# A selective scan with VectorE's and GpSimd's step loops written out

## What was changed

VectorE's and GpSimd's loops over `n` become loops of the Python program that builds the kernel, so each step has its own instructions, with constant semaphore counts and a constant column of `hlast`. On VectorE the waits for `s_last` and `s_hc` move from the head of the step to behind the first waits for `s_dBu` and `s_dA`, with `s_hc` last. TensorE's, ScalarE's and the DMA queue's loops stay.

```diff
                     @block.gpsimd
                     def _(pool):
                         pool.sem_inc(s_hc, FREE_HC)
-                        for c in range(CH):
-                            with pool.Fori(0, NS - 2 * RN + 1, 2 * RN) as n:
-                                for r in range(2):
-                                    for w in range(RN):
-                                        k = c * NS + n + (r * RN + w)
-                                        if w == 0:
-                                            pool.wait_ge(s_cb[r], (c * NS + n) * (16 // (2 * RN)) + 16)
-                                        pool.wait_ge(s_acc, k + 1 - 2 + FREE_ACC)
-                                        pool.wait_ge(s_scan, k * ND + ND + FREE_SCAN)
-                                        nc.gpsimd.tensor_tensor(hc[w][:], hst[w][:],
-                                                                cbc[r][:, w, :].unsqueeze(1)
-                                                                .to_broadcast([P, ND, BANK]), ALU.mult).then_inc(s_hc, 1)
+                        for k in range(CH * NS):
+                            g, w = divmod(k, RN)
+                            r = g % 2
+                            if w == 0:
+                                pool.wait_ge(s_cb[r], 16 * (g // 2 + 1))
+                            pool.wait_ge(s_acc, k + 1 - 2 + FREE_ACC)
+                            pool.wait_ge(s_scan, k * ND + ND + FREE_SCAN)
+                            nc.gpsimd.tensor_tensor(hc[w][:], hst[w][:], cbc[r][:, w, :].unsqueeze(1)
+                                                    .to_broadcast([P, ND, BANK]), ALU.mult).then_inc(s_hc, 1)
...
                             k = c * NS + n
-                            dve.wait_ge(s_hc, k + 1 - 2 + FREE_HC)
-                            dve.wait_ge(s_last, k + 1 - 2 + FREE_LAST)
                             for m in range(ND):
                                 f, j = divmod(m, HB)
                                 if j == 0:
                                     dve.wait_ge(s_dBu, k * NU + f + 1 + FREE_DBU)
                                 dve.wait_ge(s_dA, k * ND + m + 1)
+                                if m == 0:
+                                    dve.wait_ge(s_last, k + 1 - 2 + FREE_LAST)
+                                    dve.wait_ge(s_hc, k + 1 - 2 + FREE_HC)
                                 nc.vector.tensor_tensor_scan(hst[q][:, m, :], dA[q][:, m, :], dBu[f][:, j, :],
-                                                             hlast[:, m, ds(n, 1)], ALU.mult, ALU.add).then_inc(s_scan, 1)
+                                                             hlast[:, m, n:n + 1], ALU.mult, ALU.add).then_inc(s_scan, 1)
 
                         for c in range(CH):
-                            with dve.Fori(0, NS - 1, 2) as n:
-                                for q in range(2):
-                                    step(c, n + q, q)
+                            for n in range(NS):
+                                step(c, n, n % 2)
```

## What the kernel has to compute

```python
def step(h, inp):
    d_t, u_t, B_t, C_t = inp
    dA = jnp.exp(d_t[..., None] * A)
    dBu = (d_t * u_t)[..., None] * B_t[:, None, :]
    h = dA * h + dBu
    y = jnp.einsum('bdn,bn->bd', h, C_t)
    return (h, y)
```

## The kernel as it stood

| what | before |
|---|---|
| median of three runs | 4452.13 us (4450.41 to 4454.5) |
| profiled execution, its own time | 4454.3 us |
| profiled execution, its span | 4452.5 us |
| VectorE busy | 3424.9 us (77%) |
| GpSimd busy | 2513.8 us (56%) |
| ScalarE busy | 2771.6 us (62%) |
| TensorE matmuls busy | 3891.2 us (87%) |

### Profiler output for the unedited kernel

The page is one execution under the profiler, slowest core; times in us unless marked ns, Lnnn a source line. Parts: engine busy times, 40 slices in busy tenths (PEclk is TensorE's granted clock), DMA queues, the critical chain, the costliest instruction groups (busy, mean ns, idle before and its releaser), DMA issues. The chain is left out here.

```text
span 4452.5 us, 88652 instructions
## 1 busy us (share of the span) xinstructions
PE 3891.2 (87%) x25872; PEld 3218.8 (72%) x25872; DVE 3424.9 (77%) x3847; ACT 2771.6 (62%) x5623; POOL 2513.8 (56%) x746
## 2 busy tenths in 40 slices
PE   4699999999999855999999999998489988979999
PEld 2288988989898623899888898986355555446666
DVE  6799999999999576999999999994744444772222
ACT  3699999999999326999999999993200023021111
POOL 1189999999999421999999999993100000010000
PEclk7699999999999976999999999999589999969999
DMA  2022222222212201222222222222100000010000
GB/s 78 29 56 53 52 54 55 52 52 55 54 52 52 66 38 24 51 53 52 54 55 52 52 55 54 52 52 61 33 0 0 0 10 1 0 38 5 10 13 10
DMA packets 103829, 176.26 MB, mean 40 GB/s; under 512 B 9296, under 2 KB 31440, under 8 KB 102736
## 3 DMA queue, kind: packets, MB, share of 16 engines
q1 hardware_dynamic: 103760, 175.44, 15.5%
HBM read 161.78 MB, written 13.63 MB: 39 GB/s over the span
## 5 line engine op out<-in xcount | busy, mean ns | idle before, releaser
L936 DVE TENSOR_TENSOR_SCAN hst<-dA,hlast,dBu 128x512 f32<-128x512 f32 x2048 | 2451.0, 1261 | 84.6 <-ACT dA L856 56.9
L916 POOL TENSOR_TENSOR hc<-hst,cbc 128x2048 f32<-128x2048 f32 x512 | 2336.1, 4563 | 216.4 <-DVE hst L936 213.1
L856 ACT ACTIVATE dA<-xd,a_neg 128x512 f32<-128x512 f32 x2048 | 1304.7, 708 | 0.0
L804 PE MATMUL dBu<-dg,duT 128*128 128x128 f32 x8192 | 1251.6, 275 | 0.0
L804 PEld LDWEIGHTS dBu<-dg,duT 128*128 128x128 f32 x8192 | 1078.4, 192 | 0.0
L812 PE MATMUL yT<-ident,hc 128*128 128x128 f32 x8192 | 979.7, 273 | 8.7 <-POOL hc L916 8.7
L802 PE MATMUL dBu<-ident,dBT 128*128 128x128 f32 x4096 | 812.1, 280 | 170.2 <-DVE hst L936 156.6
L812 PEld LDWEIGHTS yT<-ident,hc 128*128 128x128 f32 x8192 | 912.8, 141 | 9.7 <-POOL hc L916 9.7
L848 ACT ACTIVATE dBT<-duT,bT 128x512 f32<-128x512 f32 x1024 | 684.5, 716 | 220.0 <-PE dBu L804 219.2
L802 PEld LDWEIGHTS dBu<-ident,dBT 128*128 128x128 f32 x4096 | 490.0, 141 | 268.4 <-DVE hst L936 256.3
L1489 DVE SCALAR_TENSOR_TENSOR hs<-psm,rw,hs 128x256 f32 x256 | 112.2, 480 | 324.2 <-PE psm L1451 324.1
(11 more groups left out here) (192 smaller groups left out, 2783.4 us busy)
## 6 DMA issues: line engine op xcount, KB each, us to landing
cbc<-c_dram SPq DMA_DIRECT2D x256, 512.0 KB, 4.9
u_dram<-u SPq DMA_DIRECT2D x8, 1024.0 KB, 3.9
ur<-u_dram SPq DMA_DIRECT2D x8, 1024.0 KB, 6.8
resid<-in_x SPq DMA_DIRECT2D x8, 512.0 KB, 7.9
w<-in_w SPq DMA_DIRECT2D x4, 1024.0 KB, 9.0
out<-resid SPq DMA_DIRECT2D x8, 512.0 KB, 2.9
wq<-in_qkv SPq DMA_DIRECT2D x6, 512.0 KB, 7.4
wmod<-in_wmod SPq DMA_DIRECT2D x1, 1536.0 KB, 6.3
```

The source lines that it names most:

```text
L804: last = nc.tensor.matmul(dst, duT[:, c * TPC + i, cols], dg[q][:, i - NC, :], start=True, stop=True)
L856: nc.scalar.activation(dA[q][:, m, :], xd[:, m, c * BANK:(c + 1) * BANK], ACT.Exp, scale=a_neg[:, m, ds(n, 1)]).then_inc(s_dA, 1)
L916: nc.gpsimd.tensor_tensor(hc[w][:], hst[w][:], cbc[r][:, w, :].unsqueeze(1) .to_broadcast([P, ND, BANK]), ALU.mult).then_inc(s_hc, 1)
L936: nc.vector.tensor_tensor_scan(hst[q][:, m, :], dA[q][:, m, :], dBu[f][:, j, :], hlast[:, m, ds(n, 1)], ALU.mult, ALU.add).then_inc(s_scan, 1)
```

## On the chip

New time over old: 0.9883, so faster.

| what | before | after |
|---|---|---|
| median | 4452.16 us (4450.41 to 4454.5) | 4399.82 us (4399.44 to 4401.36) |
| ratio | | 0.9883, 95% interval 0.9867 to 0.9898 |
| profiled execution, span | 4452.5 us | 4397.7 us |
| instructions executed | 88652 | 82620 |
| mean distance from one step's scan to the next's | 4.935 us | 4.833 us |

The kernel is 52.3 us faster. The last line is taken from the starts of all scans in the two traces, and it holds the whole gain: 512 x (4.935 - 4.833) = 52 us.

The account below looks back on a forecast made before the run. The prediction took VectorE's scans to set the pace (busy 2451.0 us, idle 84.6 us). Closing the hole after every two steps could gain up to 57 us; it counted 50, allowing for chunk ends and new waits: 4402 us, range 4388 to 4432.

Parts of the forecast that it names:

- the hole: Gap of 0.21 us on VectorE after every two steps' eight scans, 54 us over 256 pairs; predicted to close, up to 57 us.
- three of 64 ns and one address to a step: Register operations in VectorE's queue behind the wait for the product, said to fill the 0.45 us from product to next scan.
- VectorE sets the pace: Scan of the two batches, 512 steps: VectorE's scans busy 2451.0 us, idle only 84.6 us before them, while GpSimd waits.
- GpSimd's own program lies off the path: GpSimd's product takes 4.57 us and then waits for VectorE, so its own program was held not to affect the time.
- The upper bound, 57 us: Most the change could gain if the hole closes, set beside 56.9 us in 231 gaps before the scans; 50 counted.
- The "unbroken" 9.66 us: Eight scans on VectorE, two steps, taken as one stretch without a break, 4.83 us a step, followed by the hole.
- The 0.19 us: Time from a product's end to the following step's end; a product-to-scan delay below it was to close the hole.
- the next limit: TensorE: inputs of the next step's first scans ready 0.36 us before use, so part of the gain may become waits.

## Looking back

### Why the prediction was right, and where it was not

The forecast was 50 us of gain, and 52.3 us were measured. In each step VectorE runs four scans into one of two buffers, and GpSimd then multiplies that buffer by C (the product), which frees it for the scans two steps on. The main cause is the one the prediction named: before, a step's first scan started 0.415 to 0.443 us after the product that frees its buffer, since VectorE's queue still had register operations to do behind that wait; after, 0.132 us where it holds the scan up. Since two steps last one round of scans and product, this took 0.30 us off every two steps. That the product's lateness makes the hole was shown by leaving out the product of one of the four tiles in the old kernel, with VectorE's program untouched: 4412.2 us instead of 4452.8. The prediction took the register operations from the row of the scan's own line, three of 64 ns and one address to a step; of these only one stands before a step's first scan. The four that fill the delay come one from each of four lines, about 0.1 us each, so that four was the right count was luck.

The step "VectorE sets the pace" was wrong, and with it "GpSimd's own program lies off the path". Neither engine alone sets the pace; the round through both does: four scans, a delay, the product, a delay. GpSimd's half of the change lengthened the first delay from 0.078 to 0.144 and 0.170 us. Written out alone it made the old kernel 23 us slower (4475.3 us), and with VectorE's half alone the kernel took 4374.0 us, 26 us less than with both. So the whole change is a gain of 78 us and a loss of 26.

The upper bound, 57 us from the idle time in the profile, was too low: with VectorE's half alone 78 us were won, of which 60.5 us show as less idle time ahead of the scans (84.6 to 24.1 us) and 15.6 us as less busy time (2451.0 to 2435.4 us), since scans overlap and one that comes up to 0.084 us late leaves no idle time. The "unbroken" 9.66 us of eight scans, from which the prediction worked, held a second delay, of 0.15 us, between its two steps: without it they take 4.797 + 4.712 = 9.51 us. So the right total came by luck, from two errors that cancelled: more could be won than the idle time showed, and GpSimd's half took some back.

Nor did the hole close, as the prediction had it for a delay below 0.19 us. The delay fell to 0.132 us, but 33.6 us in 180 gaps still wait for the product. The 0.19 us was worked out from a step of 4.83 us; where scans follow at once, a step takes 4.712 us, and a product that ends 0.078 + 4.563 = 4.641 us after its scans leaves only 0.07 us. In the changed kernel it also starts later.

The order of the waits was credited together with the written-out program. Alone, in the loops of before, it did no good: 4460.0 us, 8 us slower, because the register operations then stood behind the wait for `dBu`, the scans' input from TensorE, which is as late. With both programs written out and the old order kept, the kernel took 4407.3 us. So the constants are what pays, 45 us, and the order adds about 7, near the edge of what was resolved.

That TensorE was the next limit was right. Its round, which takes 4.68 us from the end of the scans to the first half of `dBu` two steps on, set the step in three of the kernels, the one with only the order changed, the one with the old order written out, and the one with the short product. In the changed kernel itself no part of the gain became waits for it: 9.1 us in two gaps, against 10.8 us in six before.

The longer straight programs could also have stalled VectorE while they were fetched. They didn't: the instruction queue moved 0.57 MB in 70 packets instead of 0.30 MB in 37, and the trace of after has 0.4 us of VectorE idle time ahead of the scans that waited for nothing. The Trainium skill ("Runtime: NRT & Kernel Launch", Instruction fetch mechanics) says that a straight program is fetched ahead in order and that the cost is mostly hidden, and that it is branches that break this; the trace agrees with the first by that 0.4 us, and no run here tells the second apart.

What stays open is why GpSimd's product starts later when its waits have constant counts. The trace shows a wait instruction of its own for the scan ahead of each product, 512 of them, where in the loop a register operation carried the wait for TensorE and the product itself that for the scan. The Trainium skill ("Perfetto Trace Analysis", Identifying Dependency Chains) says that an instruction that waits on several engines may get semaphore instructions put ahead of it, and the trace agrees, with 512 such rows on that line. By its records it is 0.017 us long with one signal and 0.043 us with two, which is the difference between 0.144 and 0.170 us. That this instruction makes the whole 0.066 to 0.092 us was not tested by itself.

### What to carry to other kernels

Where two engines hand two buffers back and forth, add up the whole round, with both handing-over delays, before calling one engine the limit. With delays read from other traces, the sum gave 4.974 us a step for the kernel with GpSimd's half alone and 4.784 us for that with VectorE's, and 4.978 and 4.786 us were measured; the idle time on one engine did not give the gain. In the loops on a register here, the register operations behind the wait that came last were paid in full; moving the wait only helps if no other input is as late. And judge each engine's half of a change by itself, as one half may pay for the other.

### What the hardware showed that I had not expected

- A register operation in VectorE's queue took about 0.1 us of the way from a wait to the next scan, though its record is 0.040 to 0.064 us long; four of them made 0.39 to 0.40 us.
- The same product waited 0.078 us after the last scan in a loop with register counts, and 0.144 us (two waits) or 0.170 us (three waits) with constant ones.
- The trace put the holes of before down to ScalarE's decay (56.9 us), which was ready 5.5 to 5.9 us before the scan in nearly every step by its own records; the engine that was waited for was GpSimd.
